# Eight node units moved into the second message round, with a new engine order there, and all loops written out

## What was changed

The node units of "table" go from 44 to 36 and those of round 2 from 0 to 8; they are its first eight units. The lists of round 2 are new: the edge operations stand at other lags, the Relu with the degree factor (round2_t) goes from ScalarE to VectorE, and in round 2 the copy node_z is on ScalarE. `run` no longer makes hardware loops: every unit of every stage on SyncE, VectorE, ScalarE and TensorE is written out. The list of SyncE in round 2 gains node_load and node_store and is reordered in the same way; it and that of ScalarE are left out below.

```diff
--- before.py
+++ after.py
@@ -76,21 +76,9 @@
 
 def run(engine, quads, parts, program, q=0):
 
-    def body(q, i):
+    for q in range(q, quads):
         for u in range(RING):
-            program(*(NO_GROUPS if part.kind(q) == "off" else part.unit(i, u) for part in parts))
-
-    while q < quads:
-        kinds = [part.kind(q) for part in parts]
-        end = q + 1
-        while "edge" not in kinds and end < quads and [part.kind(end) for part in parts] == kinds:
-            end += 1
-        if end - q > 1:
-            with engine.Fori(q, end) as i:
-                body(q, i)
-        else:
-            body(q, q)
-        q = end
+            program(*(NO_GROUPS if part.kind(q) == "off" else part.unit(q, u) for part in parts))
 
 
 def gnn_kernel(nc, x, src, dst, edge_weight, W, B, out):
@@ -1516,8 +1504,8 @@
 
 
 
-        UNITS = {"table": 44, "first": 52, 1: 28, 2: 32, 3: 28, 4: 28, "last": 24}
-        NODE_UNITS = {"table": UNITS["table"], "first": UNITS["first"], 1: UNITS[1], 2: 0, 3: UNITS[3], 4: UNITS[4], "last": UNITS["last"]}
+        UNITS = {"table": 36, "first": 52, 1: 28, 2: 32, 3: 28, 4: 28, "last": 24}
+        NODE_UNITS = {"table": UNITS["table"], "first": UNITS["first"], 1: UNITS[1], 2: 8, 3: UNITS[3], 4: UNITS[4], "last": UNITS["last"]}
         NODES, n = {}, 0
         for k in UNITS:
             NODES[k] = Part(NG, 1, NODE_LAG, n, NODE_UNITS[k])
...
             begin(2)
             joined(dve, 1)
             def unit(e, n):
+                for c in e.at(4, 1):
+                    edge_ag2_ready(dve, c)
                 for c in e.at(2, 1):
+                    round_add(dve, c, 2)
+                for c in e.at(4, 1):
+                    edge_ag2(dve, c)
+                for c in e.at(3, 0):
+                    round2_xx(dve, c)
+                for c in n.at(4):
+                    node_xx(dve, c)
+                for c in n.at(6):
+                    node_nm(dve, c)
+                for c in e.at(4, 1):
+                    edge_rec2(dve, c, shift=True)
+                for c in e.at(3, 0):
+                    edge_bn2(dve, c, b_ring[:, c.s, :, :])
+                for c in e.at(3, 0):
                     edge_ag2_ready(dve, c)
-                for c in e.at(1, 1):
+                for c in e.at(3, 1):
+                    round2_t_dve(dve, c)
+                for c in e.at(3, 1):
+                    round2_xx(dve, c)
+                for c in e.at(3, 0):
+                    edge_ag2(dve, c)
+                for c in n.at(4):
+                    node_bn2(dve, c)
+                for c in n.at(4):
+                    node_ag2_ready(dve, c)
+                for c in n.at(1):
+                    node_bn(dve, c)
+                for c in n.at(4):
+                    node_ag2(dve, c)
+                for c in e.at(3, 0):
+                    edge_rec2(dve, c, shift=True)
+                for c in e.at(2, 1):
                     round_scan(dve, c, 2)
-                for c in e.at(2, 1):
-                    edge_ag2(dve, c)
+                for c in n.at(1):
+                    node_ag_ready(dve, c)
+                for c in n.at(6):
+                    node_rs3(dve, c)
+                for c in n.at(1):
+                    node_ag(dve, c)
+                for c in n.at(6):
+                    node_v(dve, c)
                 for c in e.at(1, 0):
-                    round2_xx(dve, c)
-                for c in e.at(2, 1):
-                    edge_rec2(dve, c, shift=True)
+                    round_add(dve, c, 2)
+                for c in n.at(4):
+                    node_rs2(dve, c)
+                for c in e.at(3, 1):
+                    edge_bn2(dve, c, b_ring[:, c.s, :, :])
+                for c in e.at(2, 0):
+                    round2_t_dve(dve, c)
+                for c in n.at(1):
+                    node_rs(dve, c)
                 for c in e.at(1, 0):
-                    edge_bn2(dve, c, b_ring[:, c.s, :, :])
-                for c in e.at(1, 0):
-                    edge_ag2_ready(dve, c)
-                for c in e.at(0, 0):
-                    round_add(dve, c, 2)
-                for c in e.at(1, 0):
-                    edge_ag2(dve, c)
-                for c in e.at(0, 0):
                     round_scan(dve, c, 2)
-                for c in e.at(1, 1):
-                    round2_xx(dve, c)
-                for c in e.at(1, 0):
-                    edge_rec2(dve, c, shift=True)
-                for c in e.at(0, 1):
-                    round_add(dve, c, 2)
-                for c in e.at(1, 1):
-                    edge_bn2(dve, c, b_ring[:, c.s, :, :])
+                for c in n.at(6):
+                    node_fin(dve, c)
             run(dve, UNITS[2] // RING, (EDGES[2], NODES[2]), unit)
...
         def round2_pe(pe):
             begin(2)
             joined(pe, 1)
             def unit(e, n):
+                for c in n.at(6):
+                    node_m5(pe, c)
+                for c in n.at(6):
+                    node_ss(pe, c)
                 for c in e.at(3, 1):
+                    round2_mU(pe, c)
+                for c in e.at(4, 0):
+                    round2_mf(pe, c)
+                for c in n.at(3):
+                    node_m2(pe, c)
+                for c in n.at(5):
+                    node_Tg(pe, c)
+                for c in e.at(2, 0):
+                    round2_mU(pe, c)
+                for c in e.at(2, 1):
+                    round_TB(pe, c, 2)
+                for c in e.at(4, 1):
                     round2_Tg(pe, c)
+                for c in n.at(2):
+                    node_TX(pe, c)
+                for c in n.at(5):
+                    node_mr(pe, c)
+                for c in e.at(4, 1):
+                    round2_mf(pe, c)
+                for c in e.at(3, 0):
+                    round2_Tg(pe, c)
+                for c in n.at(2):
+                    node_m1(pe, c)
                 for c in e.at(1, 0):
                     round_TB(pe, c, 2)
-                for c in e.at(1, 0):
-                    round2_mU(pe, c)
-                for c in e.at(1, 1):
-                    round_TB(pe, c, 2)
-                for c in e.at(3, 1):
-                    round2_mf(pe, c)
-                for c in e.at(2, 0):
-                    round2_Tg(pe, c)
-                for c in e.at(1, 1):
-                    round2_mU(pe, c)
-                for c in e.at(2, 0):
-                    round2_mf(pe, c)
+                for c in n.at(3):
+                    node_m3(pe, c)
             run(pe, UNITS[2] // RING, (EDGES[2], NODES[2]), unit)
 
         def round2_pool(pool):
```

More of the change, by code:

```diff
@@ L2028, in unit @@
             def unit(e, n):
+                for c in e.at(1, 0):
+                    load_roots(sp, c)
                 for c in e.at(1, 1):
                     load_roots(sp, c)
-                for c in e.at(3, 1):
+                for c in e.at(2, 0):
+                    load_more(sp, c, x_dst)
+                for c in e.at(4, 1):
                     store_rows(sp, c, F["xx"], xx_dst, b_ring, b_out)
+                for c in e.at(0, 1):
+                    load_segments(sp, c, 0)
+                for c in n.at(0):
+                    node_load(sp, c)
                 for c in e.at(0, 0):
                     load_own(sp, c, 2)
-                for c in e.at(4, 1):
+                for c in e.at(3, 0):
                     store_columns(sp, c, F["gT"], columns["g"], c_ring, c_out)
@@ L2038, in unit @@
                     store_rows(sp, c, F["feat"], table[3], d_ring, d_out)
-                for c in e.at(1, 0):
+                for c in e.at(0, 0):
+                    load_segments(sp, c, 0)
+                for c in e.at(4, 1):
+                    store_rows(sp, c, F["feat"], table[3], d_ring, d_out)
+                for c in e.at(0, 1):
                     load_more(sp, c, x_dst)
-                for c in e.at(2, 1):
-                    load_more(sp, c, x_dst)
+                for c in e.at(2, 0):
+                    store_rows(sp, c, F["xx"], xx_dst, b_ring, b_out)
+                for c in n.at(6):
+                    node_store(sp, c)
                 for c in e.at(0, 1):
                     load_own(sp, c, 2)
-                for c in e.at(1, 1):
-                    load_segments(sp, c, 0)
-                for c in e.at(3, 0):
-                    store_rows(sp, c, F["xx"], xx_dst, b_ring, b_out)
-                for c in e.at(1, 0):
[L2050 to L2053, removed]
+                for c in e.at(3, 1):
                     store_columns(sp, c, F["gT"], columns["g"], c_ring, c_out)
-                for c in e.at(0, 0):
-                    load_segments(sp, c, 0)
             run(sp, UNITS[2] // RING, (EDGES[2], NODES[2]), unit)
@@ L2063, in unit @@
             def unit(e, n):
+                for c in e.at(4, 1):
+                    edge_ag2_ready(dve, c)
                 for c in e.at(2, 1):
-                    edge_ag2_ready(dve, c)
-                for c in e.at(1, 1):
```

(57 more changed lines are left out.)

## The program it belongs to

```python
edge_index = jnp.stack([src, dst])
h = jnp.maximum(_layernorm(x), 0.0)
x = x + gcn(h, edge_index)          # three times relu(segment_sum(norm * (h @ W)[src], dst) + b), self loops in
h = jnp.maximum(_layernorm(x), 0.0)
x = x + sage(h, src, dst, edge_weight)
# sage: feat = relu(h @ W_pool + b_pool); neigh = segment_max(feat[src] * w, dst)
#       r = h @ W1_self + neigh @ W1_neigh + b1;  h2 = relu(r / |r|)
#       relu(h2 @ W2_self + segment_sum(h2[src] * w, dst) / deg @ W2_neigh + b2)
```

## Baseline

| stretch, us | what runs | PE busy (matmuls) | VectorE busy | ScalarE busy | GpSimd busy | granted clock | DMA share |
|---|---|---|---|---|---|---|---|
| 100 to 200 | table | 100.00 (568) | 86.38 | 96.16 | 76.71 | 1.00 | 0.30 |
| 300 to 400 | table, first | 85.11 (444) | 76.96 | 76.14 | 77.15 | 0.91 | 0.40 |
| 600 to 1100 | first | 472.69 (2802) | 444.39 | 405.53 | 342.75 | 0.96 | 0.57 |
| 1400 to 1500 | round 1 | 99.75 (620) | 95.79 | 69.97 | 59.85 | 1.00 | 0.77 |
| 1600 to 1650 | round 2 | 40.02 (233) | 34.99 | 33.77 | 38.72 | 0.87 | 1.03 |
| 1900 to 2000 | round 3 | 100.00 (684) | 81.56 | 80.88 | 62.18 | 1.00 | 0.72 |

### Profiler output for the unedited kernel

How to read it: one execution, slowest core, us unless ns; L and a number is a source line. 1 busy time by engine, 2 the same in 40 slices (tenths; PEclk the granted TensorE clock), 3 DMA queues, 4 the chain that set the end, 5 groups by cost and what they waited for, 6 DMA issues and landing times.

```text
span 2744.9 us, 63197 instructions
## 1 busy us (share of the span) xinstructions
PE 2448.8 (89%) x14763; PEld 1779.7 (65%) x14763; DVE 2171.8 (79%) x9010; ACT 2001.9 (73%) x5479; POOL 1791.4 (65%) x1785
## 2 busy tenths in 40 slices
PE   3999989999999999999999677789999999987970
PEld 1666657666666666767776455567777677765650
DVE  6888879888888888979999666668888688875860
ACT  2999878888888888877767566677778765655960
POOL 1777777776666666626775777657664466667747
PEclk8999999999999999999999788899999999998985
DMA  2222346555555555547886999957677587786331
GB/s 57 75 77 77 90 121 174 161 156 156 161 159 158 158 161 161 156 135 205 228 228 192 260 299 298 297 177 234 213 222 224 152 240 244 239 250 203 121 107 61
DMA packets 588111, 486.45 MB, mean 177 GB/s; under 512 B 71258, under 2 KB 485203, under 8 KB 587910
## 3 DMA queue, kind: packets, MB, share of 16 engines
q1 hardware_dynamic: 529734, 394.95, 48.2%
q0 software_dynamic: 56448, 88.86, 12.4%
q10 hardware_dynamic: 1728, 0.59, 0.1%
HBM read 252.98 MB, written 232.77 MB: 177 GB/s over the span
## 4 chain that ended last, share of the span: by engine, by line
PE 65%; POOL 10%; issue 9%; DVE 5%; ACT 4%; SPq 4%; DMA 3%; DVEq 0%; POOLq 0%; ACTq 0%
PE bank L274 13%; POOL node_table L858 7%; PE bank L423 5%; PE bank L537 5%; PE bank L409 5%; PE bank L492 4%; PE bank L904 4%; PE bank L290 4%; PE bank L399 4%; PE bank L510 4%; PE bank L1423 4%; PE bank L1424 3%; PE bank L967 2%; DMA root_ring<-root_rows 2%; POOL out L858 2%
## 5 line engine op out<-in xcount | busy, mean ns | idle before, releaser
L852 POOL DMA_INDIRECT ring<-table,edge_i x784 | 796.0, 1015 | 494.2 <-issue 274.4
L274 PE MATMUL bank<-ident,buf 128*128 128x128 f32 x3136 | 454.3, 284 | 84.2 <-DVE n_nm L517 42.8
L852 POOL DMA_INDIRECT ring<-x,edge_i x392 | 401.2, 1024 | 177.9 <-issue 109.7
L274 PEld LDWEIGHTS bank<-ident,buf 128*128 128x128 f32 x3136 | 378.5, 147 | 194.0 <-issue 183.5
L381 ACT ACTIVATE buf<-ring,n_shift,n_rs 128x128 f32<-128x128 f32 x784 | 321.4, 486 | 7.1 <-DVE n_shift L373 7.1
L474 ACT ACTIVATE buf<-ring,n_shift,n_rs 128x128 f32<-128x128 f32 x784 | 322.1, 492 | 1.2 <-DVE n_shift L466 1.2
L895 DVE TENSOR_TENSOR_SCAN buf<-seg_ring,buf,bank 128x512 f32<-128x512 bf16 x192 | 244.1, 1271 | 51.7 <-PE bank L274 39.7
L858 POOL DMA_INDIRECT node_table<-edge_t,edge_i x196 | 196.1, 1000 | 118.5 <-issue 59.4
L510 PEld LDWEIGHTS bank<-ones_col,buf 128*128 128x128 f32 x1568 | 202.8, 194 | 71.2 <-issue 64.5
L852 POOL DMA_INDIRECT e_pg<-node_table,edge_i x196 | 197.3, 1007 | 59.7 <-issue 59.7
L547 DVE SCALAR_TENSOR_TENSOR ring<-bank,n_rs,bias_two 128x128 f32<-128x128 f32 x784 | 217.9, 340 | 18.5 <-PE bank L537 10.3
(11 more groups left out here) (181 smaller groups left out, 5462.2 us busy)
## 6 DMA issues: line engine op xcount, KB each, us to landing
table<-ring SPq DMA_DIRECT2D x392, 256.0 KB, 2.5
ring<-x SPq DMA_DIRECT2D x196, 256.0 KB
out<-ring SPq DMA_DIRECT2D x196, 256.0 KB
seg_ring<-segment_rows SPq DMA_DIRECT2D x245, 128.0 KB
ring<-table SPq DMA_DIRECT2D x98, 256.0 KB
x_dst<-ring SPq DMA_DIRECT2D x49, 256.0 KB, 3.3
ring<-table,edge_i POOLq DMA_INDIRECT x784
ring<-x_dst SPq DMA_DIRECT2D x49, 256.0 KB, 5.8
```

What stands on the lines that cost most here:

```text
L274: last = pe.transpose(to[:, j * P:(j + 1) * P], rows[:, j, :], ident[:, :])
L852: pool.indirect_dma_start(out=to[:, c.s, j, :], out_offset=None, in_=from_, in_offset=index_of(k, c, j), bounds_check=limit.register, oob_ ...
```

## Timing with the edit

The edit cost 0.99% of the run time.

The kernel became slower: 2776.47 us median (2774.43 to 2778.25) against 2749.54 us for the kernel before in the same comparison, a ratio of 1.0099 with a 95% interval of 1.0082 to 1.0117. The prediction said 2714 us, faster.

A forecast was written before the change was run, and what follows sets the result against it. The prediction took GpSimd's scatters to hold the edge stage's start (0 us) and VectorE to bound round 2's node-carrying units. 2749 - 47 (loops) + 12 (round 2: 28 - 10 + 6 - 12) = 2714 us, range 2690 to 2742.

The forecast's parts named there:

- The first stage gives nothing: Start of the edge stage: the node stage ends some 55 us earlier, but everything waits for GpSimd's scatters; counted 0 us.
- The loops: Edge stage: nine loop turns at 5.5 us each, 50 us, less 3 for GpSimd's gathers; 47 us saved.
- looser order: Round 2: the new order lets later units run near GpSimd's 10.4 us instead of 11.5; 12 us saved.
- one more unit of lag: Round 2: the new order's deeper lag adds 6 us.
- The node units: Round 2: eight units with node work need 15 us of VectorE, +3.5 us each; 28 us added, less some 10.
- the round's empty start: Start of round 2: some 10 of the node units' 28 us fall into it and are not paid.
- The way to slower that was named: Round 2: instruction fetches through full DMA queues, order 3 us per unit worse, half the edge-stage gain; about 2765 us, slower 0.08.

## Review

### Why the prediction was wrong

**The main cause.** The new order of round 2 costs more than the written-out loops give back, and the time that the shorter first stage sets free isn't on the path, so nothing pays for the node units that round 2 takes over. Loops written out: -33 us (2747.1 to 2713.7). New order of round 2 on top: +38 us (to 2751.5). Node units moved: +25 us (to 2776.5). The last time comes from another comparison; by the ratios to the kernel before (0.9884, 1.0024, 1.0099) the three steps are -32, +38 and +21, and their sum is the measured +27.

**The first stage gives nothing: right.** The prediction said that GpSimd's scatters, not the node units, hold the start of the edge stage. With 36 units VectorE ends its node work at 277.5 us and waits 59.8 us for the first gather; edge work starts at 337.3 instead of 332.1. With half of the scatters left out it starts at 276.8 with 36 units and at 331.1 with 44, and the times are 2701.9 and 2727.1 us: only then is the move worth anything.

**The loops: right in the edge stage, 47 us forecast there and 46.7 measured, but 33 in the kernel's time.** The loop turns of the edge stage are gone, and a unit takes 16.2 us all through. Two things were left out of the sum: with the loops out alone the scatters of the first stage end 8.5 us later (last start at 327.3 instead of 318.8), and round 2 took 6.7 us longer in that kernel's profiled execution, the slowest of its four. PE waited 6.7 us more there, for the load of root_ring and for the scan. Before, VectorE had nine gaps of 3.3 us in the edge stage, whose four-unit turns have about 290 VectorE operations; round 1, with about 140 a turn, shows no such repeated gap. The Trainium skill, Runtime: NRT & Kernel Launch, section Instruction fetch mechanics, says that a taken branch to code outside the small window held by the engine must fetch it first. These rows agree with that, but no run here shows that the gaps are fetches; shown is that they go with the loops.

**The new order of round 2: the step that failed.** The prediction took 12 us off for a "looser order" that would let units without node work run near GpSimd's 10.4 us, and added 6 us for one more unit of lag. That was read from busy times and from the depth of the lags, not from what each operation waits for. (PE was read as 7 to 8 us per unit; its row has 40.0 of 50 us, 9.2 us per unit, at a granted clock of 0.87.) In the trace the units without node work take 13.4 us instead of 11.4: the last 36 scans need 240.6 us, where 204.8 passed before from the 13th scan to the 49th. The lag was sized about right: the tail behind the scans is 8 us longer. The order alone, with no node unit in the round, costs 38 us, where the prediction had it save 6. The largest part that was found is a closed wait between PE and VectorE: the Relu that empties PE's bank (`round2_t`, moved from ScalarE to VectorE) stands behind a reciprocal, a bn_stats and a 0.98 us wait for it, and PE stands about 3 us per unit for it, because the next group's matmul uses the same bank. With that one operation put directly behind the residual sum ahead of it the kernel took 2754.2 us, 22 less (15 by the ratios), and PE's wait there fell from 52.4 to 29.6 us. The rest of the 38 us isn't split into causes; in it are the longer tail and PE's wait for ScalarE's copy of the transposes, 14.0 us in the last 36 scans.

PE was not free at this place before either: it stood 41.8 us in those scans at the same matmul, for the load of root_ring and for the scan. The new order replaced that wait by a longer one, 55.6 us, and put the 14.0 us beside it. The PE clock goes with the waits: eight matmuls (L892) take 1.09 us at the full 2.4 GHz and 2.00 us at 1.2 GHz behind a gap of 3.8 us. The granted clock over the last 36 scans was 0.82 instead of 0.88, and PE was busy 171.4 us instead of 159.8 with as many matmuls, 12 of the 36 us that these scans lost. How much of that is the clock isn't shown: with the loops alone out PE was busy 160.6 us in them at 0.85.

**The node units: near in size per unit, too hopeful in sum.** VectorE was forecast at 15 us in a unit that carries both; the spacing of the node operations is 15.8 to 16.1 us in the full units, with VectorE busy 43.0 and PE 44.6 of 49 us. The prediction put 18 us on them (28 less 10 that would fall into the round's empty start); the move cost 25 us in the times, 21 by the ratios. The empty start took none of it in: from the last scan of round 1 to the first of round 2 pass 33.8 us with the node units, and 23.1 with the same order without them.

**The way to slower that was named** was instruction fetches through full queues together with an order 3 us per unit worse. The order came out worse, by 2.0 us per unit, and the DMA share fell (1.03 to 0.88) instead of holding anything up. Nothing here speaks for the fetches: the gaps of VectorE that grew in round 2 with the loops out follow PE's waits for the load of root_ring.

**Open.** Why that load lands later with the loops out; what else in the order costs time beside the place of the Relu; and whether the old order, with the node units put into it, would have carried them for less, which wasn't tried.

### What to carry to other kernels

Before work is moved out of a stage, ask which engine's own stream ends that stage: here GpSimd issued 196 scatters, most of them 1.28 us apart, with 36 node units beside them as with 44, and the node units just filled that time. A new engine order is costed by following one unit round its waits (here scan, bn_stats, the Relu that frees the bank, the next matmul), since busy shares cannot show a loop in which two engines wait for each other by turns. Changes that come together hide each other: the loops alone were a gain of 33 us.

### What the runs showed that was not expected

The written-out kernel executes fewer instructions but loads more code: 57,544 instead of 63,197, while the two instruction queues moved 2.02 and 1.66 MB instead of 0.80 and 1.25.

GpSimd's scatters slow down a little in time with the node units. Most take 0.97 us, and one in a while 1.43. With loops most of the slow ones were 27.4 us apart, four node units; with the loops out most are 6.85 us apart, one node unit (below, the chain of the kernel after). From the first scatter to the last pass 254.5 us before, 262.8 with the loops out alone and 259.4 in the kernel after. What they collide with isn't shown.

```profile
98.53 1.44 POOL node_table L846
105.38 1.43 POOL node_table L846
112.23 1.43 POOL node_table L846
119.07 1.44 POOL node_table L846
```
